# One core's gated delta rule block with an FP4 feed-forward part: weight chunks in homes of their own, part of their quantising on GpSimd, a new order

## The chip, the core and the metric

The kernel runs on one core of a Trainium2 chip. The metric is the device time in microseconds of one launch. The core has five engines that run their own instruction streams and meet at semaphores: TensorE (PE, with its weight loads shown apart as PEld), VectorE (DVE), ScalarE (ACT), GpSimd (POOL) and SyncE (SP), which here issues every DMA.

## What is computed

Two sequences of 4096 rows of 256 values go through one layer: a gated delta rule mixer with 8 heads of 128, a layer norm, a feed-forward part in which both operands of each product are rounded to a 4-bit grid in blocks of 16, and a second layer norm.

```python
qkvz = x @ W_qkvz; ba = x @ W_ba
q, k, v = split(silu(causal_conv4(q k v of qkvz)))
beta = sigmoid(b); g = -exp(A_log) * softplus(a + dt_bias)
core = chunk_gated_delta_rule(l2norm(q), l2norm(k), v, g, beta)   # a state per head, carried from chunk to chunk
h = norm_weight * rmsnorm(core) * silu(z)
x = layernorm(x + h @ W_out)
fp4(a): scale = max|a| over 16 / 6;  grid 0 .5 1 1.5 2 3 4 6 times sign times scale
up, gate = fp4(x) @ fp4(w_up).T, fp4(x) @ fp4(w_gate).T
x = layernorm(x + fp4(silu(gate) * up) @ fp4(w_down).T)
```

w_gate and w_up are 704 x 256, w_down is 256 x 704.

## The kernel before

The rows are taken in 32 tiles, t = 0 to 31, each with 128 rows of both sequences. The loop over tiles is software-pipelined. For each engine `ORDER` holds one string of steps, written out by hand or by a planner: `name.index`, a lag (`+1` works on the next tile, `-1` on the last one) and for TensorE the PSUM bank after the `@`. `program` unrolls a string over the tiles and leaves out what has no tile; steps named in `ONCE` run for tile 0 alone. Each engine works strictly in its order. Semaphores do the rest: `filled` and `emptied` count the steps of a kind that TensorE has put into a bank and that DVE or ACT has taken out, and TensorE waits before it puts a step into a bank until the last step in that bank is emptied.

The steps of a tile that matter here:

- `conv.j` (24 of them, L510): one head's q, k or v columns; ACT scales (`conv`), DVE adds three taps (`tap.m.k`, two heads at a time, L932), and the last tap frees the banks; `silu.m` follows on ACT. `sumsq.s.b` turns heads of k and q, and ACT squares them (L752).
- `gexp`, `gsum`, `decay.g` use ACT's exponential, `silu`, `z`, `gate` its SiLU; a change between them shows as an ACT_TABLE_LOAD.
- `kk`, then on GpSimd `sel`, `ecc`, `unit`, then `first` on DVE, and the chain `P.2, XX.2, ..., P.16, XX.16, P32, X32, P64, X64` that inverts a triangular matrix, each link with a copy on ACT or DVE between (L567, L575).
- `vt`, `ks`, `qs`, `y`, `o`, `ds`: the delta rule of one half; `norm`, `ff`, `gated`, `hT`, `proj.b` (L637): its output, then `ln`, `x1`, `quant_x`, `xq`, `gate`, `up`, `quant_h`, `hq`, `down`, `ln2`, `out` and the store of half b. A quantisation has five parts in `quantise`: parts 0 and 1 find the scale, 2 and 3 the rounding constant, part 4 (three instructions, L358 to L360) adds it, takes it off and multiplies by the scale. For activations parts 0 to 3 are on DVE, part 4 is on GpSimd; all share the scratch tiles `amax`, `qy`, `qm`.

The feed-forward weights come in ten chunks: 0 to 7 are 88 rows x 512 values (w_gate and w_up), 8 and 9 are 128 x 704 (w_down). `wl.c` on SP loads a chunk into one of two homes, the tiles `hh` and `sg`, in turn, once the chunk before last has been turned. `wq.c.0` (parts 0 and 1) and `wq.c.1` (parts 2, 3 and 4) quantise it on DVE. `wt.n` turns it on TensorE and DVE copies it to `wgu` or `wd` (L1141 to L1148). The chunks share `amax`, `qy` and `qm` too, so each goes through the parts after the one before. All of this runs among the steps of tiles 0 and 1.

## Time and profile before

| | us |
|---|---|
| median of 3 runs (3642.92 to 3649.05) | 3645.82 |
| the profiled execution's own time | 3637.63 |
| its span, first to last instruction | 3635.9 |
| TensorE busy | 3419.6 |
| VectorE busy | 2823.7 |
| ScalarE busy | 2390.1 |
| GpSimd busy | 1170.4 |

The page gives busy time by engine and in 40 slices of the span, and the chain of work that ended last. The trace behind it can be asked for a stretch of time, for the waits of one engine and for what ended them, or for single instructions. A busy time is not yet a bound: what counts is which engine is waited for in the stretch in question. The granted TensorE clock of a stretch stands as a share of full speed.

### The profile page before, as it was taken

The page shows a single profiled execution, that of the slowest core. Times are in us where ns is not written, and L with a number is a line of the kernel's source. Part 1 is how long each engine was busy: PE and PEld are TensorE (multiplying, and loading weights), DVE is VectorE, ACT ScalarE, POOL GpSimd, SP SyncE. Part 2 cuts the span into 40 slices and gives each one's busy share as a digit, 9 for nine tenths or more (in the row PEclk, how much of TensorE's full clock was granted, in tenths as well). Part 3 has the DMA queues.
Part 4 walks back from the last instruction along what each step waited for, and adds up shares of the span by engine and source line. Part 5 has one row for each costly group of instructions (what it writes and reads, how often), then busy time and mean ns, then how long its engine had stood idle before and what let it go on. Part 6 is the DMA issues. An engine that isn't in the chain of part 4 may idle for free.

```text
span 3635.9 us, 132712 instructions
## 1 busy us (share of the span) xinstructions
PE 3419.6 (94%) x56652; PEld 2856.4 (79%) x56652; DVE 2823.7 (78%) x7412; ACT 2390.1 (66%) x7297; POOL 1170.4 (32%) x1133
## 2 busy tenths in 40 slices
...
GB/s 95 21 14 14 20 19 16 19 14 14 19 20 16 19 14 14 20 19 16 17 16 14 20 19 16 19 14 14 19 20 16 18 14 14 20 19 16 19 5 6
DMA packets 53047, 67.05 MB, mean 18 GB/s; under 512 B 8168, under 2 KB 35688, under 8 KB 52456
## 3 DMA queue, kind: packets, MB, share of 16 engines
...
## 4 chain that ended last, share of the span: by engine, by line
PE 71%; DVE 14%; ACT 9%; issue 5%; POOL 0%; DMA 0%; SPq 0%; POOLq 0%; DVEq 0%; ACTq 0%
PE bank L510 16%; PE bank L652 8%; PE bank L637 6%; PE bank L535 6%; PE bank L554 5%; PE bank L575 4%; PE bank L567 4%; PE bank L609 4%; ACT XTF L700 3%; PE bank L621 3%; PE bank L615 2%; PE bank L662 2%; ACT XW L700 2%; DVE qk L932 2%; DVE S L1068 2%
## 5 line engine op out<-in xcount | busy, mean ns | idle before, releaser
L510 PE MATMUL bank<-xT,wq 128*128 128x262 f32 x3072 | 826.7, 399 | 30.0 <-ACT gT L700 9.4
L932 DVE SCALAR_TENSOR_TENSOR qk<-bank,cw,qk 128x256 f32<-128x256 f32 x1536 | 652.2, 473 | 144.8 <-ACT qk L700 140.9
L358 POOL TENSOR_TENSOR qy<-qy,qm 128x256 f32<-128x256 f32 (+1 forms) x128 | 154.3, 1205 | 1634.3 <-DVE qm L356 1634.3
L510 PEld LDWEIGHTS bank<-xT,wq 128*128 128x128 f32 x3072 | 551.2, 193 | 152.0 <-issue 41.6
L700 ACT ACTIVATE qk<-bank,cw 128x256 f32<-128x256 f32 x512 | 243.8, 476 | 228.6 <-PE bank L510 223.8
L652 PE MATMUL bank<-wgu,xqT 128*128 128x352 f32 x1024 | 357.8, 478 | 5.7 <-issue 4.8
L932 DVE SCALAR_TENSOR_TENSOR vv<-bank,cw,vv 128x256 f32<-128x256 f32 x768 | 317.3, 473 | 3.6 <-ACT vv L700 1.3
L554 PE MATMUL bank<-qk 128*128 128x128 f32 x2048 | 278.3, 279 | 9.5 <-DVE vv L932 5.6
L554 PEld LDWEIGHTS bank<-qk 128*128 128x128 f32 x2048 | 258.1, 193 | 31.7 <-issue 19.1
L609 PE MATMUL bank<-S,qk 128*128 128x128 f32 x2048 | 277.7, 281 | 3.1 <-issue 2.9
L752 ACT ACTIVATE bank<-bank 128x128 f32<-128x128 f32 x1024 | 272.2, 266 | 9.5 <-PE bank L517 5.5
L637 PE MATMUL bank<-wo,yy 128*128 128x256 f32 x1024 | 236.5, 384 | 25.3 <-DVE vt L1059 24.5
L609 PEld LDWEIGHTS bank<-S,qk 128*128 128x128 f32 x2048 | 248.4, 193 | 14.8 <-ACT zs L765 8.7
L652 PEld LDWEIGHTS bank<-wgu,xqT 128*128 128x128 f32 x1024 | 183.0, 194 | 81.1 <-issue 13.9
L535 PE MATMUL bank<-wq,xT 128*128 128x512 f32 x512 | 241.5, 594 | 0.0
L700 ACT ACTIVATE vv<-bank,cw 128x256 f32<-128x256 f32 x256 | 117.1, 470 | 180.9 <-PE bank L510 180.9
L637 PEld LDWEIGHTS bank<-wo,yy 128*128 128x128 f32 x1024 | 189.3, 190 | 54.4 <-DVE vt L1059 30.2
L700 ACT ACTIVATE vt<-bank,nk 128x128 f32<-128x128 f32 x512 | 145.7, 368 | 130.0 <-PE bank L558 129.9
L575 PEld LDWEIGHTS bank<-W,XX 32*32 32x32 f32 x16384 | 154.2, 104 | 88.8 <-issue 87.3
L765 ACT ACTIVATE zs<-bank 128x512 f32<-128x512 f32 x128 | 75.7, 591 | 189.2 <-PE bank L535 188.8
L575 PE MATMUL bank<-W,XX 32*32 32x32 f32 x16384 | 171.2, 194 | 29.8 <-issue 26.6
L700 ACT ACTIVATE yy<-bank 128x512 f32<-128x512 f32 x256 | 148.2, 592 | 76.4 <-PE bank L637 46.7
...
## 6 DMA issues: line engine op xcount, KB each, us to landing
E<-gate_rows SPq DMA_DIRECT2D x128, 256.0 KB, 3.2
...
gate_rows<-gT SPq DMA_DIRECT2D x32, 8.0 KB, 1.3
...
```

The costliest lines, as they stand in the source:

```text
L358: step(behind().tensor_tensor(y, y, m, ALU.add))
L510: last = pe.matmul(ps[:, 0:NB * (HALO + P)], wq[:, k, col:col + D], xT[:, par, k, :, :], start=(k == 0), stop=(k == CB - 1))
L535: last = pe.matmul(ps[:, :], xT[:, par, k, b, HALO:], wz, start=(k == 0), stop=(k == CB - 1))
L554: last = pe.matmul(ps[:, col(h)], qk[:, par, H + h, b, :], qk[:, par, other + h, b, :], start=True, stop=True)
L567: last = pe.matmul(ps[q, wide(u)], MK[q, u, q], XX[q, 1, u, :], start=True, stop=True)
L575: last = pe.matmul(ps[q, wide(u)], XX[q, 0, u, :], W[q, u, :], start=True, stop=True)
L609: last = pe.matmul(ps[:, col(h)], qk[:, par, first + h, b, :], S[:, b * H + h, :], start=True, stop=True)
L637: last = pe.matmul(ps[:, 0:C], yy[:, h, :], wo[:, h, :], start=(h == 0), stop=(h == H - 1))
L652: last = pe.matmul(ps[:, 0:IH], xqT[:, k, b, :], wgu[:, k, c:c + IH], start=(k == 0), stop=(k == CB - 1))
L700: return act.activation(dst, src, ACT.Copy, **kw)
L752: ins = act.activation(square, square, ACT.Square, accum_out=ss[:, s // 2, b, h:h + 1])
L932: dve.scalar_tensor_tensor(out=a, in0=src[:, :, k:k + P], scalar=cw[:, j, k:k + 1], in1=a, op0=ALU.mult, op1=ALU.add).then_inc(conv_tapped ...
```

## The change

Each chunk gets a home of its own: chunks 0 to 3 lie in `oo` and `yy`, 4 to 7 in `x1pre`, `hqT`, `xqT` and `x1`, 8 in `hh`, 9 in `sg`. SP issues all ten loads inside the first `load` step, two behind each of the four groups of `W_qkvz` and two more ahead of `W_out`, and the `wl` steps are gone. Each chunk has a semaphore of its own. The steps that first write those tiles for real (`qs`, `y`, `proj`, `x1`, `xq`, `hq`) wait until the chunk there has been turned. Part 4 of each chunk becomes a GpSimd step, `wq.c.2`. And all five strings of `ORDER` are written anew, for every tile. Of the strings of TensorE and DVE the diff shows parts.

```diff
@@ -80,46 +80,46 @@
     "PE": """
-        hT.1.0-1@1 ds.1.1-1@2 hT.1.1-1@0 kk.1.0@1 proj.1-1@4 kk.1.1@0 z.0.0@6 wt.6@4 conv.23@2 qs.0.0@6 xT+1@1 ks.0.0@7
-        conv.0+1@0 ba+1@4 P.2@5 conv.1+1@1 z.0.1@4 XX.2@3 conv.2+1@2 wt.7@6 kq.0.0@1 conv.3+1@4 vt.0.0@5 P.4@0
-        conv.4+1@1 conv.5+1@5 conv.6+1@6 XX.4@3 conv.7+1@4 xq.0-1@2 conv.8+1@7 P.8@0 gate.0.0-1@2 conv.9+1@5 vt.0.1@3
...
+        z.0.0@3 conv.22@1 conv.23@2 xT+1@3 ks.0.0@7 ba+1@6 wt.5@0 conv.0+1@3 P.2@5 conv.1+1@4 z.0.1@6 XX.2@1 conv.2+1@0
+        kq.0.0@5 conv.3+1@1 P.4@3 conv.4+1@6 vt.0.0@2 conv.5+1@4 xq.0-1@0 XX.4@3 conv.6+1@1 conv.7+1@3 vt.0.1@0 P.8@5
+        conv.8+1@2 conv.9+1@7 gate.0.0-1@6 XX.8@5 conv.10+1@6 wt.6@4 gate.0.1-1@4 P.16@0 conv.11+1@5 wt.7@1 qs.0.1@0
+        up.0.0-1@1 XX.16@3 up.0.1-1@2 conv.12+1@4 kq.0.1@3 conv.13+1@7 P32@0 gsum+1@6 sumsq.0.0+1@5 wt.8@1 ks.0.1@2
...
     "ACT": """
-        z.1.1-1 conv.22 silu.9 hT.1.0-1 hT.1.1-1 silu.10 z.0.0 conv.23 xT+1 conv.0+1 gexp+1 conv.1+1 silu.11 z.0.1 XX.2
-        silu.0+1 qs.0.0 conv.2+1 conv.3+1 vt.0.0 conv.4+1 conv.5+1 conv.6+1 silu.1+1 XX.4 conv.7+1 conv.8+1 xq.0-1
-        vt.0.1 conv.9+1 XX.8 gate.0.0-1 conv.10+1 qs.0.1 conv.11+1 gate.0.1-1 XX.16 silu.2+1 P32 diag X32.0 X32.1
-        conv.12+1 silu.3+1 P64.0 gsum+1 P64.1 conv.13+1 sumsq.0.0+1 conv.14+1 X64.0 silu.4+1 conv.15+1 y.0.0 y.0.1 X64.1
-        vt.1.0 silu.5+1 silu.6+1 vt.1.1 conv.16+1 norm.0 xq.1-1 conv.17+1 sumsq.0.1+1 hq.0.0-1 gate.1.0-1 sumsq.1.0+1
-        hq.0.1-1 silu.7+1 silu.8+1 sumsq.1.1+1 gate.1.1-1 z.1.0 decay.0+1 sumsq.2.0+1 conv.18+1 hT.0.0 conv.19+1
-        sumsq.2.1+1 hT.0.1 qs.1.0 decay.1+1 decay.2+1 qs.1.1 sumsq.3.0+1 y.1.0 y.1.1 sumsq.3.1+1 hq.1.0-1 norm.1
-        conv.20+1 conv.21+1 hq.1.1-1 decay.3+1""",
+        hq.1.0-2 hq.1.1-2 norm.1-1 z.1.1-1 decay.2 conv.20 hT.1.0-1 hT.1.1-1 decay.3 conv.21 z.0.0 xT+1 qs.0.0 conv.22
+        conv.23 silu.10 gexp+1 conv.0+1 conv.1+1 z.0.1 XX.2 conv.2+1 silu.11 conv.3+1 vt.0.0 conv.4+1 XX.4 xq.0-1
+        conv.5+1 vt.0.1 silu.0+1 gate.0.0-1 silu.1+1 conv.6+1 conv.7+1 silu.2+1 XX.8 conv.8+1 conv.9+1 conv.10+1
+        conv.11+1 qs.0.1 gate.0.1-1 XX.16 conv.12+1 diag conv.13+1 P32 sumsq.0.0+1 X32.0 X32.1 conv.14+1 P64.0 gsum+1
+        X64.0 conv.15+1 P64.1 y.0.0 hq.0.0-1 y.0.1 vt.1.0 silu.3+1 norm.0 xq.1-1 X64.1 silu.4+1 vt.1.1 sumsq.0.1+1
+        gate.1.0-1 silu.5+1 hq.0.1-1 silu.6+1 gate.1.1-1 silu.7+1 sumsq.1.0+1 conv.16+1 conv.17+1 sumsq.1.1+1 decay.0+1
+        qs.1.0 hT.0.0 decay.1+1 z.1.0 hT.0.1 conv.18+1 silu.8+1 conv.19+1 sumsq.2.0+1 qs.1.1 sumsq.2.1+1 sumsq.3.0+1
+        silu.9+1 y.1.0 y.1.1 sumsq.3.1+1""",
     "DVE": """
...
+        wq.7.1 kk.1.0 proj.1-1 kk.1.1 wt.4 first wq.8.0 tap.11.0 gates.0+1 tap.11.1 tap.11.2 P.2 gates.1+1 tap.0.0+1
...
+        quant_h.1.1-1 quant_h.1.2-1 quant_h.1.3-1 kq.1.1 wq.4.1+1 ks.1.1 wt.0+1 tap.9.0+1 tap.9.1+1 down.0-1 ln2.0-1
+        out.0-1 tap.9.2+1 wq.5.0+1 proj.0 ln.0 egn+1 x1.0 quant_x.0.0 o.1.0 norms+1 quant_x.0.1 o.1.1 scan.2+1 wq.5.1+1
+        wt.1+1 kk.0.0+1 quant_x.0.2 norm.1 ds.1.0 kk.0.1+1 gated.1 quant_x.0.3 wq.6.0+1 wq.6.1+1 down.1-1 scan.3+1
+        wt.2+1 ln2.1-1 tap.10.0+1 tap.10.1+1 ds.1.1 wt.3+1 tap.10.2+1 wq.7.0+1""",
...
     "POOL": """
-        rstd.0.1-1 quant_x.0.4-1 quant_h.0.4-1 quant_x.1.4-1 ff.0 kt.1.0 sel.0+1 kt.1.1 quant_h.1.4-1 rstd.1.0-1 sel.1+1
-        sel.2+1 ecc.0+1 ecc.1+1 ecc.2+1 sel.3+1 ff.1 nk+1 unit.0.0+1 rstd.0.0 ecc.3+1 rstd.1.1-1 kt.0.0+1 unit.0.1+1
-        kt.0.1+1 unit.1.0+1 unit.1.1+1""",
+        wq.7.2 rstd.1.1-2 rstd.0.1-1 kt.0.1 wq.8.2 wq.9.2 wq.0.2+1 wq.1.2+1 wq.2.2+1 kt.1.0 quant_h.0.4-1 quant_x.1.4-1
+        kt.1.1 ff.0 wq.3.2+1 wq.4.2+1 quant_h.1.4-1 rstd.1.0-1 sel.0+1 rstd.0.0 sel.1+1 ecc.0+1 ecc.1+1 wq.5.2+1
+        unit.0.0+1 ff.1 nk+1 sel.2+1 quant_x.0.4 wq.6.2+1 ecc.2+1 sel.3+1 kt.0.0+1 ecc.3+1 unit.0.1+1 unit.1.0+1
+        unit.1.1+1""",
     "SP": """
-        wl.0+1 wl.1+1 wl.2 wl.3 wl.4 wl.5 wl.6 wl.7 wl.8 wl.9 gout+1 gin.0+1 gin.1+1 gin.2+1 gin.3+1 store.0-1 store.1-1
-        load+2""",
+        store.0-2 gin.2 gin.3 load+1 store.1-2 gout+1 gin.0+1 gin.1+1""",
@@ -128,7 +128,7 @@
          "y": NB * NG, "o": NB * NG, "ds": NB * NG, "hT": NB * NG, "proj": NB,
          "P": len(LEVELS), "XX": len(LEVELS), "P32": 1, "X32": NB, "P64": NB, "X64": NB,
          "xq": NB, "gate": NB * 2, "up": NB * 2, "hq": NB * 2, "down": NB, "wt": 12}
-ONCE = ("wl", "wq", "wt", "wo")
+ONCE = ("wq", "wt", "wo")
 def place(kind, at):
@@ -384,17 +384,29 @@
         wqkvz_loaded = [sem(f"wqkvz_loaded{i}") for i in range(4)]
         wo_loaded = sem("wo_loaded")
         wo_ready = sem("wo_ready")
-        w_loaded = [sem(f"w_loaded{i}") for i in range(2)]
+        w_loaded = [sem(f"w_loaded{c}") for c in range(10)]
         w_step = sem("w_step")
         nega_exp = sem("nega_exp")
         n_small = 5
         def chunk(c):
-            rows, shape = (WP, [2, C]) if c < 8 else (P, [1, I])
-            cols = shape[0] * shape[1]
-            home = (hh[:, 0:I] if c % 2 == 0 else sg[:, :, :].rearrange("p a c -> p (a c)"))[0:rows, 0:cols]
-            return home, rows, cols
+            rows, cols = (WP, 2 * C) if c < 8 else (P, I)
+            if c < 4:
+                home = (oo, yy)[c // 2][:, c % 2 * G:(c % 2 + 1) * G, :].rearrange("p h c -> p (h c)")
+            elif c < 8:
+                home = (x1pre[:, :, :], hqT[:, 0:G, :], xqT[:, :, :, :].rearrange("p k b c -> p (k b) c"),
+                        x1[:, :, :])[c - 4].rearrange("p a c -> p (a c)")
+            else:
+                home = hh[:, 0:I] if c == 8 else sg[:, :, :].rearrange("p a c -> p (a c)")
+            return home[0:rows, :], rows, cols
+
+        def quantise_weights(eng, hold, c, parts):
+
+            home, rows, cols = chunk(c)
+            step, behind = chain(eng, hold, w_step, 10 * c + min(2 * parts[0], 7))
+            for part in parts:
+                quantise(behind, step, home, qy[0:rows, 0:cols], qm[0:rows, 0:cols], amax[0:rows, :, :], cols, home, part)
         with nc.Block() as block:
             @block.sync
@@ -443,6 +455,14 @@
                                  W_qkvz[k * P:(k + 1) * P, :].rearrange("p (h d) -> p h d", d=HD)[:, :, i * D:(i + 1) * D]
                                  ).then_inc(wqkvz_loaded[i], 16)
+            def weight(c):
+                home, rows, cols = chunk(c)
+                if c < 8:
+                    src = (w_gate, w_up)[c // 4].rearrange("(i p) c -> p i c", p=WP)[:, 2 * (c % 4):2 * (c % 4) + 2, :]
+                    sp.dma_start(home.rearrange("p (i c) -> p i c", i=2), src).then_inc(w_loaded[c], 16)
+                else:
+                    sp.dma_start(home, w_down[(c - 8) * P:(c - 7) * P, :]).then_inc(w_loaded[c], 16)
+
             for t, kind, at, _ in program(ORDER["SP"]):
                 par = t % 2
                 if kind == "load":
@@ -453,6 +473,10 @@
                     if t == 0:
                         for i in range(4):
                             wqkvz(i)
+                            for c in range(2 * i, 2 * i + 2):
+                                weight(c)
+                        for c in (8, 9):
+                            weight(c)
                         sp.dma_start(wo[:, :, :], W_out.rearrange("(h d) c -> d h c", d=D)).then_inc(wo_loaded, 16)
                         sp.dma_start(nw[:, :], norm_weight.rearrange("(d o) -> d o", o=1)).then_inc(wo_loaded, 16)
                 elif kind == "store":
@@ -474,17 +498,6 @@
                     hold.wait_ge(*kt_scaled.at(t - 1, g + 1))
                     sp.dma_start(E[:, g * G:(g + 1) * G, :], gate_rows[par, g * G:(g + 1) * G, :].partition_broadcast(P)
                                  ).then_inc(gates_in[g].sem, 16)
-                elif kind == "wl":
-
-                    c, = at
-                    home, rows, cols = chunk(c)
-                    hold.wait_ge(filled["wt"].sem, max(c - 1, 0))
-                    if c < 8:
-                        src = (w_gate, w_up)[c // 4].rearrange("(i p) c -> p i c", p=WP)[:, 2 * (c % 4):2 * (c % 4) + 2, :]
-                        dst = home.rearrange("p (i c) -> p i c", i=2)
-                    else:
-                        src, dst = w_down[(c - 8) * P:(c - 7) * P, :], home
-                    sp.dma_start(dst, src).then_inc(w_loaded[c % 2], 16)
             for b in range(NB):
                 sp.wait_ge(*stored[b].at(NT - 1, 16))
@@ -823,12 +836,14 @@
                 elif kind == "qs":
                     hold.wait_ge(*egn_ready.at(t, 1))
                     hold.wait_ge(*full(t0, "hT", b0, rest[0]))
+                    hold.wait_ge(*full(0, "wt", 1))
                     for n in range(G):
                         h = rest[0] * G + n
                         u = b * H + h
                         ins = copy(oo[:, h, :], four[:, n, :], scale=eg[:, par, 1, u:u + 1])
                 elif kind == "y":
                     hold.wait_ge(*full(t0, "proj", b0))
+                    hold.wait_ge(*full(0, "wt", 3))
                     ins = copy(yy[:, rest[0] * G:(rest[0] + 1) * G, :], four)
                 elif kind == "hT":
                     hold.wait_ge(*full(t, "o", b, rest[0]))
@@ -843,6 +858,7 @@
                 hold.wait_ge(*full(t, kind, *at))
                 if kind == "xq":
                     hold.wait_ge(*full(t - 1, "up", b, 1))
+                    hold.wait_ge(*full(0, "wt", 6))
                     ins = copy(xqT[:, :, b, :], ps[:, 0:C].rearrange("p (k c) -> p k c", k=CB))
                 elif kind == "gate":
@@ -851,6 +867,7 @@
                     ins = act.activation(sg[:, rest[0], :], ps[:, 0:IH], ACT.Silu)
                 elif kind == "hq":
                     hold.wait_ge(*full(t0, "down", b0))
+                    hold.wait_ge(*full(0, "wt", 5))
                     ins = copy(hqT[:, 3 * rest[0]:3 * rest[0] + 3, :], ps[:, 0:3 * P].rearrange("p (i c) -> p i c", i=3))
                 ins.then_inc(done, 1)
@@ -868,7 +885,9 @@
             hold = Gate(pool)
             for t, kind, at, _ in program(ORDER["POOL"]):
                 par = t % 2
-                if kind == "nk":
+                if kind == "wq":
+                    quantise_weights(pool, hold, at[0], (4,))
+                elif kind == "nk":
                     hold.wait_ge(*ss_read.at(t, 2))
                     hold.wait_ge(*emptied["vt"].at(t - 2, FILLS["vt"]))
                     pool.tensor_tensor(nk[:, par, :], sk[:, par, :], half_pow[:, 0, :], ALU.pow).then_inc(nk_ready.sem, 1)
@@ -1068,6 +1087,7 @@
                         ins = dve.scalar_tensor_tensor(out=s, in0=s, scalar=eg[:, par, 0, u0 + n:u0 + n + 1], in1=four[:, n, :],
                                                        op0=ALU.mult, op1=ALU.add)
                 elif kind == "proj":
+                    hold.wait_ge(*full(0, "wt", 4))
                     ins = dve.tensor_tensor(x1pre[:, b, :], ps[:, 0:C], xin[:, par, b, :], ALU.add)
                 ins.then_inc(emptied[kind].sem, 1)
@@ -1087,6 +1107,7 @@
                     hold.wait_ge(*rstd_ready[0].at(t, b + 1))
                     hold.wait_ge(*stored[b].at(t, 0))
+                    hold.wait_ge(*full(0, "wt", 7))
                     dve.tensor_scalar(x1[:, b, :], x1pre[:, b, :], mv[:, b, 0:1], rstd[:, b:b + 1],
                                       ALU.subtract, ALU.mult).then_inc(x1_ready.sem, 1)
                 elif kind == "quant_x":
@@ -1127,11 +1148,9 @@
                 elif kind == "wq":
                     c, half = at
-                    home, rows, cols = chunk(c)
-                    step, behind = chain(dve, hold, w_step, 10 * c + (4 if half else 0))
-                    hold.wait_ge(w_loaded[c % 2], 16 * (c // 2 + 1))
-                    for part in (2, 3, 4) if half else (0, 1):
-                        quantise(behind, step, home, qy[0:rows, 0:cols], qm[0:rows, 0:cols], amax[0:rows, :, :], cols, home, part)
+                    if half == 0:
+                        hold.wait_ge(w_loaded[c], 16)
+                    quantise_weights(dve, hold, c, (2, 3) if half else (0, 1))
                 elif kind == "wt":
                     n, = at
                     hold.wait_ge(*full(0, "wt", n))
```

## Rows read from the trace of the kernel before

**Rows 1.** the page, busy time and share of the span of each engine

```profile
PE 3419.6 (94%) x56652; PEld 2856.4 (79%) x56652; DVE 2823.7 (78%) x7412; ACT 2390.1 (66%) x7297; POOL 1170.4 (32%) x1133
```

**Rows 2.** chain of waits (start us, us, what): proj.0 of tiles 0, 1, 30

```profile
190.29 3.46 PE bank L637 x16
...
297.59 3.72 PE bank L637 x16
...
3456.54 3.72 PE bank L637 x16
```

**Rows 3.** stretch table of seven whole tiles, 839.19 to 1601.80 us: closing row

```profile
sum 762.61, PE 738.09 PEld 619.11 DVE 604.85 ACT 522.42 POOL 254.66; mean PE 105.44 PEld 88.44 DVE 86.41 ACT 74.63 POOL 36.38
```

**Rows 4.** TensorE waits, 400 to 3200 us (awaited: us, times, longest)

```profile
PE bank L575 <- issue: 21.8, 18, 2.3
PE bank L637 <- DVE vt L1059: 21.2, 26, 0.8
PE bank L567 <- issue: 11.7, 15, 2.2
PE bank L581 <- ACT XW L700: 9.5, 25, 0.4
PE bank L510 <- ACT gT L700: 7.6, 23, 0.4
```

**Rows 5.** start by stretch: length, busy us (count) by engine, clock, DMA share, GB/s

```profile
41.00:66.00 25.00, 8.63 (x41) 6.82 (x39) 24.00 (x50) 9.75 (x35) 0.00 (x0) 0.70 0.22 68
66.00:92.00 26.00, 12.13 (x63) 9.59 (x61) 24.43 (x55) 13.15 (x53) 5.11 (x6) 0.70 0.09 21
92.00:110.80 18.80, 12.14 (x69) 9.81 (x70) 18.23 (x30) 6.44 (x10) 10.90 (x10) 0.86 0.10 30
110.80:150.00 39.20, 32.63 (x1175) 26.26 (x1176) 36.80 (x96) 18.10 (x43) 0.00 (x0) 0.89 0.05 13
```

**Rows 6.** timeline of TensorE at 110 us: P.2 of tile 0

```profile
110.79 1.93 PE L567 MATMUL bank<-XX,MK 32*32 32x32 f32 x128 [5.53 <-DVE XX L1013]
```

**Rows 7.** timeline of VectorE: part 4 (512 wide), a tap, part 4 (704 wide)

```profile
55.34 0.69 DVE L358 TENSOR_TENSOR qy<-qy,qm 88x512 f32<-88x512 f32 x1
...
56.78 0.69 DVE L360 TENSOR_TENSOR sg<-qy,amax 88x512 f32<-88x512 f32 x1
57.39 0.87 DVE L932 SCALAR_TENSOR_TENSOR vv<-bank,cw,vv 128x256 f32<-128x256 f32 x2
...
153.28 0.89 DVE L360 TENSOR_TENSOR sg<-qy,amax 128x704 f32<-128x704 f32 x1
```

**Rows 8.** GpSimd's groups by form: count | busy us, mean ns | idle before

```profile
L358 POOL TENSOR_TENSOR qy<-qy,qm 128x704 f32<-128x704 f32 x64 | 107.5, 1679 | 975.7 <-DVE qm L356 975.7
L874 POOL TENSOR_TENSOR nk<-sk,half_pow 128x16 f32<-128x16 f32 x32 | 93.2, 2912 | 0.0
L360 POOL TENSOR_TENSOR hh<-qy,amax 128x704 f32<-128x704 f32 x64 | 88.8, 1388 | 5.0
```

**Rows 9.** timeline of a steady tile: GpSimd and VectorE side by side

```profile
1045.60 1.05 POOL L896 TENSOR_TENSOR kT<-kT,E 128x512 f32<-128x512 f32 x1
...
1045.74 0.95 DVE L349 TENSOR_SCALAR amax<-amax 128x44 f32<-128x44 f32 x1
```

**Rows 10.** ScalarE's groups, 400 to 3200 us: table loads, two of five groups

```profile
L707 ACT ACT_TABLE_LOAD x51 | 65.4, 1283 | 0.9
...
L718 ACT ACT_TABLE_LOAD x25 | 32.1, 1283 | 0.4
```

**Rows 11.** timeline of ScalarE around the table load ahead of gsum

```profile
1019.41 1.28 ACT L756 ACT_TABLE_LOAD   x1
1020.71 0.20 ACT L756 ACTIVATE eg<-bank 128x32 f32<-128x32 f32 x1
```

**Rows 12.** chain of waits, end: proj.1 and xq.0 of the last tile

```profile
3573.40 3.71 PE bank L637 x16
...
3582.45 0.67 PE bank L646 x2
```

More of the change, by code:

```diff
@@ L82 @@
     "PE": """
-        ds.1.0-1@1 conv.20@7 conv.21@3 hq.1.1-2@6 kk.0.0@5 wt.4@2 z.1.1-1@0 kk.0.1@1 down.1-2@4 conv.22@3 wt.5@7
-        hT.1.0-1@1 ds.1.1-1@2 hT.1.1-1@0 kk.1.0@1 proj.1-1@4 kk.1.1@0 z.0.0@6 wt.6@4 conv.23@2 qs.0.0@6 xT+1@1 ks.0.0@7
-        conv.0+1@0 ba+1@4 P.2@5 conv.1+1@1 z.0.1@4 XX.2@3 conv.2+1@2 wt.7@6 kq.0.0@1 conv.3+1@4 vt.0.0@5 P.4@0
-        conv.4+1@1 conv.5+1@5 conv.6+1@6 XX.4@3 conv.7+1@4 xq.0-1@2 conv.8+1@7 P.8@0 gate.0.0-1@2 conv.9+1@5 vt.0.1@3
-        XX.8@0 qs.0.1@6 conv.10+1@4 conv.11+1@2 P.16@1 gate.0.1-1@6 wt.8@6 up.0.0-1@3 XX.16@5 up.0.1-1@0 wt.9@1 P32@7
```

33 lines of the change are left out of this document (15 added, 18 removed).

## The prediction

> **What bounds the kernel now.** I read the page first, then the chain of waits, then the stretch tables, then TensorE's waits. TensorE is busy for 94% of the span, no other engine above 78% [rows 1]. So the question by stage is what TensorE waits for.
>
> In the steady part the chain shows proj.0 at 297.59 (tile 1) and at 3456.54 (tile 30) [rows 2]: 3158.95 us for 29 tiles, 108.93 us each. Seven whole tiles hold 105.44 us of TensorE each, of 108.94; VectorE has 86.41 and ScalarE 74.63 [rows 3]. TensorE is the bound, with 3.5 us a tile to be won at most. From 400 to 3200 us (25.7 tiles) its longest waits are "issue" in the 32x32 products, 21.8 + 11.7 us, which no other engine ends, and three that one does: the first instruction of proj.0 on the `vt` of ks.1.1, 21.2 us; P32 on ScalarE's `XW`, 9.5; a conv on `gT`, 7.6 [rows 4]. The three make 38.3 us, 1.5 a tile. An order alone can win that, or lose as much.
>
> The start is another matter. From 41 to 150 us VectorE is busy 103.5 of 109 us and TensorE 65.5; ahead of P.2 TensorE has 32.9 of 69.8, and P.2 itself comes after 5.53 us of idling for `first` on VectorE [rows 5, 6]. There VectorE is the bound, and what it carries beside tile 0 is the weights. proj.0 of tile 0 starts at 190.29 [rows 2].
>
> **The weights' part 4 leaves VectorE.** A 512-wide chunk spends 0.69 us three times on it, from 55.34 to 57.47: 2.13 us. A 704-wide one spends 0.89 three times, with the gaps 2.74 [rows 7]. Eight and two chunks: 17.0 + 5.5 = 22.5 us of VectorE, all in a stretch where it is the bound.
>
> **It lands on GpSimd, inside a chain.** There the 704-wide form takes 1.68 + 1.68 + 1.39 = 4.75 us (L359 is the same operation as L358); by columns the 512-wide one is 4.75 x 512 / 704 = 3.45 us, an estimate [rows 8]. All chunks share `amax`, `qy` and `qm`, so part 0 of the next waits on VectorE's queue until GpSimd is through, and everything behind it on VectorE waits too: the taps, and behind these TensorE's banks. The order puts other steps between. A tap takes 0.87 us [rows 7]. Before wq.3.0 stand three taps, 2.6 us: 0.9 short. Before wq.5.0 a copy and three taps: 0.4 short. Before wq.6.0 only wt.1 and two kk, while wq.5.2 stands behind ecc.0 and ecc.1: about 3 short. Before wq.7.0 there is more, but wq.6.2 stands behind unit.0.0, sel.2 and nk, the last alone 2.91 us [rows 8]: about 1.5. Together 6 us.
>
> The two engines also get in each other's way: a VectorE instruction of 44 columns begun at 1045.74 took 0.95 us and ended at 1046.69, with GpSimd's kT product (1045.60 + 1.05 = 1046.65) [rows 9]. I take 2 us for that, since most of what lies beside part 4 is taps, which read a bank. So P.2 comes 17 - 6 - 2 = 9 us earlier. After it come the two 704-wide chunks: 5.5 us of VectorE, TensorE now 32.6 of 39.2 us [rows 5]; I take 4. The start gives -13 us. Its ends: -22.5 if every wait is hidden, and if none is, GpSimd's 8 x 3.45 + 2 x 4.75 = 37.1 us replace 22.5 on VectorE, +15.
>
> The Trainium skill (SBUF — State Buffer, "Who interferes with whom") says that VectorE and GpSimd share one pair of ports under an exclusive lock, which a VectorE instruction with two SBUF inputs or in a two-port mode needs, and that the loser waits for the whole instruction. By that rule each of the 30 new GpSimd instructions can stop VectorE for its full length, the 37 us just named; rows 9 agree with it as to the lock.
>
> **The loads.** They give nothing of their own: from 41 to 66 us VectorE had 24.0 of 25 us busy [rows 5], so it was not waiting for data. SP's ten issues move ahead of W_out, and eight of them among W_qkvz; the k, v and z columns come later by two, four and six issues. The first conv needs q only, and the gate rows leave SP long after. I take 0, between 0 and +2. The six added waits on `wt` cost 0: in TensorE's order wt.4 stands before qs.0.0, wt.7 before y and wt.11 before proj.0 of tile 0, and later tiles pass them without an instruction.
>
> **The steady order.** What can go: y.1.0 now takes the bank of ks.1.1, with down.0 and proj.0 between (0.82 a tile); between XX.16 and P32 stand up, conv, kq, conv and not one gate step (0.37); gsum's bank goes to hq.0.0, after X64.0 and conv.15 (0.30) [rows 4]. What can come: P64.0, P64.1 and X64.0 follow X32 with one conv between, while ScalarE has sumsq.0.0 and both X32 first; ds.0.1 takes the bank of sumsq.0.1, which ScalarE reaches only after norm.0, silu.4 and vt.1.1; up.0.1 takes the bank of conv.8, and tap.4.2, which frees it, is late because ScalarE now takes gate.0.0 ahead of conv.6 to conv.9. No row shows these three; the nearest are the waits of the same kind, 0.30 to 0.82. I take 0.5 each, 1.5 a tile, which is what goes. Sum 0, between -1.5 a tile (all hidden) and the +2.6 named next.
>
> ScalarE gets more to do. Before, the five groups of table loads, two of which are shown (51 and 25 loads), hold 153 in 25.7 tiles, 6 a tile [rows 10]: gexp, gsum, and decay.0 to decay.3 in one go. In the new string z.1.0 and silu.8 stand between decay.1 and decay.2: four visits to the exponential, 8 loads, +2 x 1.28 = 2.57 us a tile. ScalarE's 108.94 - 74.63 = 34 us of idling [rows 3] hides it; with that cover gone it costs up to 2.57 x 29 = 75 us.
>
> The row itself: the load at 1019.41 lasts 1.28, and the next activation starts at 1020.71, 0.02 us behind it [rows 11]. The Trainium skill (ScalarE: Activation LUTs, "What ACT_TABLE_LOAD costs") puts 1283 ns of load and about 1380 ns of drain on each switch. By that the two loads would be 5.3 us of ScalarE a tile; the row shows the load but not the drain, so the sum keeps to the row.
>
> **The end.** TensorE finishes proj.1 of the last tile at 3577.11 and starts xq.0 at 3582.45 [rows 12], since quant_x.0.1 to 0.3 come after proj.1 on VectorE. In the new string they come before it: 5.3 us go. They stand ahead of o.1.1 and gated.1, which gives about 1.3 back. -4, between -5.3 and 0.
>
> **Sum.** 3637.63 - 13 + 0 + 0 - 4 = 3620.6 us for an execution like the profiled one. The median of the runs shown, 3645.82, lies 8.2 us above it, so 3645.8 - 17 = 3629. A difference under 0.2%, 7.3 us, I call no change; about what a measurement of this kernel can tell.
>
> **Rivals.** (a) The new steady order does remove its waits: of 1.5 us a tile 1.2 go, x 29 = 35 us, 3594. For it: the three sites above are plainly loosened. Against: three others are tightened. (b) Slower: ScalarE comes late in each tile, in the stretch from gsum to ds.0.1, and its two more table loads reach TensorE. If one of them does, 1.28 x 29 = 37 us, 3645.8 - 17 + 37 = 3666. It decides from (17 + 7.3) / 29 = 0.84 us a tile. For it: tighter banks; against: 31% idle. (c) The start gains nothing, as GpSimd's chain takes the place of VectorE's load (by the lock of rows 9, and with the skill's rule in full): 3645.8 - 4 = 3642, no change. Against: GpSimd is idle from 41 to 66 us [rows 5].
>
> **How the numbers follow.** Forecast 0.43, (a) 0.17, (b) 0.24, (c) 0.14, other 0.02. The forecast's own range is 3612 to 3642. Faster: 0.37 + 0.17 + 0.03 = 0.57. Same: 0.06 + 0.11 + 0.01 = 0.18. Slower: 0.25. The range 3588 to 3668 reaches through most of (a) and (b) and leaves out some 0.17.
>
> **What would show it.** Right: P.2 of tile 0 near 102 us and its proj.0 near 177; VectorE busy 22 us less up to 150 us, GpSimd 37 us more; proj.0 to proj.0 still 109 us; no wait on `vt` L1059 ahead of proj; 8 table loads a tile; xq.0 of the last tile right behind proj.1. Wrong: P.2 still near 110 us, with VectorE idle behind GpSimd's L360; or a distance per tile off by more than 0.3 us, with waits for ScalarE's L752 or XW.

## The result, and the profile after

The changed kernel takes 3590.28 us (3581.63 to 3594.61), the kernel before beside it 3644.37: ratio 0.986, 95% interval 0.984 to 0.988. That is 54 us off where I forecast 17, near the time of rival (a), 3594. The page of the changed kernel, busy time and share of each engine:

```profile
PE 3415.6 (95%) x56652; PEld 2862.8 (80%) x56652; DVE 2792.6 (78%) x7382; ACT 2458.3 (69%) x7361; POOL 1229.6 (34%) x1163
```

VectorE has 31 us less than in [rows 1] and GpSimd 59 more; the 30 instructions that changed places are in the counts. TensorE's work is the same 3416 us in a shorter span. Where the time went is in its chain of waits (start, us, what), at proj.0 of tiles 0, 1, 30 and 31 and proj.1 of tile 31:

```profile
175.34 5.41 PE bank L650 x16
285.04 3.46 PE bank L650 x16
...
3414.35 3.46 PE bank L650 x16
3512.34 3.45 PE bank L650 x16
3529.41 3.69 PE bank L650 x16
```

Against [rows 2], the span being 3583.9 instead of 3635.9 us: 12.6 us are won up to proj.0 of tile 1 (15.0 up to that of tile 0), 29.6 in the 29 tiles from there to tile 30 (107.91 a tile for 108.93), and 9.8 behind that. My terms were 13, 0 and 4. TensorE's waits from 400 to 3200 us (awaited: us, times, longest):

```profile
PE bank L588 <- issue: 21.5, 18, 2.2
PE bank L580 <- issue: 13.3, 18, 1.9
PE bank L523 <- issue: 9.1, 6, 2.3
PE bank L515 <- ACT zs L778: 6.6, 26, 0.3
```

The three waits on another engine of [rows 4], 1.5 us a tile, are gone; one of 0.25 has come, before xT, whose bank ScalarE has first to empty of z.0.0. None of the three sites that I had priced at 0.5 each shows one. The new wait stands behind a table load:

```profile
1064.75 1.28 ACT L778 ACT_TABLE_LOAD   x1 [6.37 <-PE bank L548]
1066.05 0.60 ACT L778 ACTIVATE zs<-bank 128x512 f32<-128x512 f32 x1
1066.70 0.66 PE L515 MATMUL bank<-cst,xin 128*128 128x128 f32 x4 [0.25 <-ACT zs L778]
```

In the new string z.0.0 follows `decay.3` and a scaling, so its SiLU needs a load; before, it followed `silu.10` and needed none. ScalarE idles 6.37 us in front of the load, not behind it: the load begins only when the bank of z.0.0 is full, and its 1.28 us are more than the 0.25 of the wait. By these rows one table load does reach TensorE, for 0.25 us a tile. ScalarE's table loads in that stretch, five groups (count | busy, mean ns | idle before), of which the first two and the last:

```profile
L778 ACT ACT_TABLE_LOAD x78 | 100.1, 1283 | 199.4 <-PE bank L548 198.9
L731 ACT ACT_TABLE_LOAD x52 | 66.7, 1283 | 1.0
...
L720 ACT ACT_TABLE_LOAD x26 | 33.4, 1283 | 0.5
```

They are 208, 8 a tile, as forecast from [rows 10]. Last, the start (length, busy us of PE, PEld, DVE, ACT, POOL, clock, DMA share, GB/s) and P.2 of tile 0:

```profile
41.00:66.00 25.00, 13.56 (x69) 10.80 (x69) 21.40 (x51) 21.39 (x74) 13.59 (x11) 0.84 0.16 54
66.00:92.00 26.00, 15.69 (x77) 13.53 (x77) 21.07 (x40) 8.57 (x26) 22.62 (x20) 0.71 0.00 0
```

```profile
101.84 1.67 PE L580 MATMUL bank<-XX,MK 32*32 32x32 f32 x106 [5.58 <-DVE XX L1032]
```

GpSimd now has 36 of 51 us where it had 5 [rows 5]. P.2 comes 8.95 us earlier than in [rows 6]; I had said 9. One sign that I had named did not come: up to 150 us VectorE is busy 114.11 us for 122.00 before, 8 less and not 22. It is some 9 us further on in its work by then, and its instructions take longer beside GpSimd (below).

### The profile page after: what moved, and what is told of

Same layout as the page of the kernel before. It is cut to its first block, busy times and chain, and to the rows that moved or that the text cites. A ratio compares the mean times of both kernels' runs of the same rounds, so it can differ in the third digit from the quotient of the medians.

```text
span 3583.9 us, 132932 instructions
## 1 busy us (share of the span) xinstructions
PE 3415.6 (95%) x56652; PEld 2862.8 (80%) x56652; DVE 2792.6 (78%) x7382; ACT 2458.3 (69%) x7361; POOL 1229.6 (34%) x1163
## 4 chain that ended last, share of the span: by engine, by line
PE 90%; issue 4%; DVE 3%; ACT 2%; POOL 2%; DMA 0%; SPq 0%; POOLq 0%; ACTq 0%; DVEq 0%
PE bank L523 18%; PE bank L665 9%; PE bank L622 6%; PE bank L567 6%; PE bank L650 6%; PE bank L548 6%; PE bank L580 4%; PE bank L675 4%; PE bank L588 4%; PE bank L628 3%; PE bank L634 3%; PE bank L640 3%; PE bank L530 3%; PE bank L609 2%; PE bank L615 2%
## 5 line engine op out<-in xcount | busy, mean ns | idle before, releaser
L358 POOL TENSOR_TENSOR qy<-qy,qm 128x704 f32<-128x704 f32 (+2 forms) x138 | 167.8, 1216 | 1055.1 <-DVE qm L356 1055.1
L933 POOL TENSOR_TENSOR rstd<-var,half_pow 128x1 f32<-128x1 f32 x128 | 71.6, 560 | 1057.6 <-DVE var L1099 1055.7
L951 DVE SCALAR_TENSOR_TENSOR vv<-bank,cw,vv 128x256 f32<-128x256 f32 x768 | 324.5, 474 | 78.8 <-ACT vv L713 78.8
L665 PE MATMUL bank<-wgu,xqT 128*128 128x352 f32 x1024 | 348.8, 469 | 2.9 <-issue 1.9
L713 ACT ACTIVATE qk<-bank,cw 128x256 f32<-128x256 f32 x512 | 232.6, 477 | 172.7 <-PE bank L523 171.9
L622 PE MATMUL bank<-S,qk 128*128 128x128 f32 x2048 | 268.0, 276 | 1.9 <-issue 0.8
L580 PEld LDWEIGHTS bank<-XX,MK 32*32 32x32 f32 x16384 | 157.0, 105 | 75.8 <-issue 73.9
```

Of the source, the lines that this page charges most:

```text
L358: step(behind().tensor_tensor(y, y, m, ALU.add))
L580: last = pe.matmul(ps[q, wide(u)], MK[q, u, q], XX[q, 1, u, :], start=True, stop=True)
L622: last = pe.matmul(ps[:, col(h)], qk[:, par, first + h, b, :], S[:, b * H + h, :], start=True, stop=True)
L665: last = pe.matmul(ps[:, 0:IH], xqT[:, k, b, :], wgu[:, k, c:c + IH], start=(k == 0), stop=(k == CB - 1))
L713: return act.activation(dst, src, ACT.Copy, **kw)
L951: dve.scalar_tensor_tensor(out=a, in0=src[:, :, k:k + P], scalar=cw[:, j, k:k + 1], in1=a, op0=ALU.mult, op1=ALU.add).then_inc(conv_tapped ...
```

## Experiments

Each is timed against the kernel before on its own chip. The table has the start of proj.0 in three tiles from the chain of each profiled execution, and what follows from it. Three kernels with the same steady order (e7, e10, e13) give 107.23, 107.48 and 107.49 us a tile, so 0.25 is about what a distance per tile is good for. The times of one kernel spread more: the 17 of the kernel before beside e8 run from 3622.81 to 3648.95. For what an edit is worth the ratio of the medians stands beside the distance, which is from one execution.

| kernel | ratio (95%) | tile 0 | tile 1 | tile 30 | per tile | span |
|---|---|---|---|---|---|---|
| before | 1 | 190.29 | 297.59 | 3456.54 | 108.93 | 3635.9 |
| changed | 0.986 (0.984 to 0.988) | 175.34 | 285.04 | 3414.35 | 107.91 | 3583.9 |
| e1_homes | 0.9992 (0.998 to 1.0005) | 191.04 | 298.95 | 3457.09 | 108.90 | 3631.9 |
| e2_offload | 1.0051 (1.0036 to 1.0067) | 206.75 | 314.49 | 3472.07 | 108.88 | 3649.7 |
| e3_part4_dve | 0.9895 (0.9877 to 0.9913) | 189.21 | 298.48 | 3427.56 | 107.90 | 3594.8 |
| e4_y_first | 1.0405 (1.0388 to 1.0423) | 194.93 | 308.40 | 3611.03 | 113.88 | 3791.1 |
| e8_proj_bank | 0.9919 (0.9897 to 0.9941) | 190.05 | 297.41 | 3420.64 | 107.70 | 3599.6 |
| e9_bank_and_p32 | 0.9971 (0.9955 to 0.9987) | 201.62 | 309.42 | 3449.55 | 108.28 | 3629.5 |
| e14_end | 0.9978 (0.9964 to 0.9992) | 202.44 | 307.99 | 3454.09 | 108.49 | 3630.4 |
| e5_more_tables | 1.0087 (1.0067 to 1.0108) | 178.85 | 292.15 | 3494.14 | 110.41 | 3661.4 |
| e12_tables_at_gexp | 0.9912 (0.9886 to 0.9938) | 176.41 | 290.98 | 3437.40 | 108.50 | 3605.2 |
| e7_xt_bank0 | 0.9814 (0.9791 to 0.9838) | 174.40 | 283.50 | 3393.18 | 107.23 | 3559.7 |
| e10_chunk7_dve | 0.9803 (0.9775 to 0.983) | 174.11 | 282.66 | 3399.71 | 107.48 | 3568.7 |
| e13_two_scales | 0.9809 (0.9782 to 0.9837) | 174.23 | 283.27 | 3400.51 | 107.49 | 3566.2 |

**Homes and loads alone.** The changed kernel with every string of before, less the wl steps, and

```diff
-            quantise_weights(dve, hold, c, (2, 3) if half else (0, 1))
+            quantise_weights(dve, hold, c, (2, 3, 4) if half else (0, 1))
```

> The changed kernel with the order of the kernel before put back on every engine (only the wl steps of the sync queue are gone, as the loads are now all begun at once) and with part 4 of the weights' quantising back on VectorE: homes and loads alone. If the loads are worth nothing of their own, as I forecast, TensorE's start moves by less than 1 us and the time is that of the kernel before, 3644 us, within 4. Rival: VectorE did wait for weights somewhere between 19 and 150 us, and the early loads give a part of the 13 to 15 us by which proj.0 of tile 0 and 1 came earlier: then proj.0 of tile 0 lies well ahead of 190.3 and the time at 3632 to 3640.

3637.51 against 3641.07: the interval holds 1. The homes and the early loads are worth nothing by themselves.

**The offload under the old order.** The same, with part 4 on GpSimd and its steps put into the old string:

```diff
-        ff.0 kt.1.0 sel.0+1 kt.1.1 quant_h.1.4-1 ...
+        wq.0.2+1 wq.1.2+1 ff.0 kt.1.0 wq.2.2+1 sel.0+1 wq.3.2+1 kt.1.1 quant_h.1.4-1 ...
```

> The same, and part 4 of every chunk on GpSimd, with each wq.c.2 put into GpSimd's string of the kernel before where it has least to stand behind; every other string as in the kernel before. It does the one part that I held to be the whole gain of the start. If the offload earns the start by itself: proj.0 of tile 0 some 10 to 15 us ahead of 190.3, the distance per tile 108.9 us as before, the time 3631 to 3635. Rival (c): VectorE's queue waits for GpSimd in the chain over amax, qy and qm, and without an order made for it the start gains nothing or loses (proj.0 of tile 0 at 188 to 205, time 3642 to 3660). Either way the steady part must not move, if its gain belongs to the order alone.

3658.59: 18 us slower than before, proj.0 of tile 0 15.7 us later than in e1, the distance per tile as in e1. VectorE's waits from 40 to 110 us, the four groups that matter:

```profile
DVE amax L346 <- POOL yy L360: 9.3, 2, 5.4
DVE amax L346 <- POOL oo L360: 6.3, 2, 3.9
DVE amax L346 <- POOL x1pre L360: 3.9, 1, 3.9
DVE amax L346 <- POOL hqT L360: 2.3, 1, 2.3
```

21.8 us of waiting for GpSimd's last instruction of the chunk before, in exchange for the 22.5 taken off VectorE. This is the chain of rival (c), as bad as the end that I gave it (+15).

**The new order without the offload.**

```diff
-            quantise_weights(dve, hold, c, (2, 3) if half else (0, 1))
+            quantise_weights(dve, hold, c, (2, 3, 4) if half else (0, 1))
```

and the ten wq steps taken out of GpSimd's string.

> The changed kernel, its new order kept on every engine, with part 4 back on VectorE (the wq.c.2 steps are gone from GpSimd's string). If the gain is the sum of a start that the offload earns (some 13 us) and of an order that earns the rest (29.7 us in 29 tiles, 9.8 at the end), the distance per tile stays at 107.9 us, proj.0 of tile 0 goes from 175.3 back to about 188 and the time is 3590 + 13 = 3603. Rival: the new order carries the start too, then 3590 to 3595 here; or the offload carries more than I think, then above 3610.

3598.48, ratio 0.9895; the changed kernel's 0.986 is lower by 0.0035, or 13 us; the two intervals touch, so the rows of the start carry this. P.2 of tile 0 is at 111.04, so the offload moved it by 9.2, and proj.0 by 13.9. The distance per tile and the end belong to the order. The same edit thus costs 15.7 us up to proj.0 in the one order and gains 13.9 in the other.

**One wait of the old order, by moving a step.**

```diff
-        qs.1.1@7 y.1.0@5 proj.0@2 y.1.1@6 sumsq.3.1+1@2 ...
+        qs.1.1@7 y.1.0@5 y.1.1@6 proj.0@2 sumsq.3.1+1@2 ...
```

> The kernel before with one step of TensorE's string moved: y.1.1 ahead of proj.0, so that the wait of proj.0 for the bank that ks.1.1 frees on VectorE (21.2 us in 26 tiles, 0.82 each) has work in front of it. Theory: TensorE is the bound and a dependency wait taken away is won in full, 0.8 x 31 = 25 us, so 3619 us and a distance of 108.1 us per tile. Rival: the time only moves on, to the next wait (y.1.1 itself for the state, or o.1.0 and o.1.1 for y), because the tile is held by the chain over the state from ks through proj, and the distance stays at 108.9, the time at 3644.

3787.4: 146 us slower. Neither number came. Timeline of TensorE in a steady tile, and the stretches around it (same columns as above):

```profile
1105.28 1.16 PE L615 MATMUL bank<-vt,XTF 128*128 128x128 f32 x8 [3.24 <-ACT bank L752]
1106.27 5.31 PE L637 MATMUL bank<-wo,yy 128*128 128x256 f32 x16
```

```profile
1102.00:1105.30 3.30, 0.06 (x2) 0.02 (x1) 2.24 (x9) 3.19 (x14) 3.22 (x5) 1.00 0.00 0
1105.30:1109.30 4.00, 4.00 (x16) 3.39 (x17) 0.00 (x0) 0.00 (x0) 0.34 (x1) 0.64 0.00 0
```

The wait of 0.82 is gone, but y.1.1's bank 6 is that of sumsq.3.0, which ScalarE reads late: 3.24 us in its place. And behind such a wait the granted clock was 0.64 over 4 us, so part of them at 1.2 GHz, and proj.0 took 5.31 us, where the timeline of e8 has 3.62. The rise per tile, 4.95, is more than the waits alone: from 400 to 3200 us TensorE idles 2.95 us a tile longer, and is busy 2.0 us longer with the same work, at a granted clock of 0.98 where it was 1.00.

**The same wait, by changing a bank.**

```diff
-        qs.1.1@7 y.1.0@5 proj.0@2 y.1.1@6 ...
+        qs.1.1@7 y.1.0@5 proj.0@4 y.1.1@6 ...
```

> The kernel before with one bank number changed: proj.0 goes into bank 4 (last read by ScalarE for hT.0.1, long done) instead of bank 2, which ks.1.1 has only just filled and VectorE has to empty first. No step is moved, so unlike the swap of y.1.1 nothing new comes up for ScalarE's queue. If a dependency wait of TensorE is worth its own length: 0.82 x 31 = 25 us off, 108.1 us per tile, 3616 against 3641. Rival: the wait is taken up elsewhere in the tile, 108.9 per tile and no change.

3601.05 against 3627.59: 26.5 us off by one digit, as expected. The wait for `vt` is gone from the list. The timelines of TensorE in a steady tile, the kernel before first, then e8, show y.1.0, proj.0, y.1.1 and sumsq.3.1:

```profile
944.04 1.06 PE L615 MATMUL bank<-vt,XTF 128*128 128x128 f32 x8
945.92 3.72 PE L637 MATMUL bank<-wo,yy 128*128 128x256 f32 x16 [0.83 <-DVE vt L1059]
949.48 1.05 PE L615 MATMUL bank<-vt,XTF 128*128 128x128 f32 x8
950.37 0.60 PE L517 MATMUL bank<-cst,qk 128*128 128x128 f32 x4
```

```profile
943.16 1.06 PE L615 MATMUL bank<-vt,XTF 128*128 128x128 f32 x8
944.06 3.62 PE L637 MATMUL bank<-wo,yy 128*128 128x256 f32 x16
947.51 1.11 PE L615 MATMUL bank<-vt,XTF 128*128 128x128 f32 x8
948.46 0.60 PE L517 MATMUL bank<-cst,qk 128*128 128x128 f32 x4
```

From the first to the fourth start it is 6.33 us before and 5.30 in e8: 1.03, that is the wait and 0.2 us beside it. The distance falls by 1.23, the rest being within the 0.25; by the ratio it is 29 us, 0.95 a tile. This one edit gives the steady part about as much as the whole new order.

**And P32's wait.** e8, and

```diff
-        ... wt.9@1 P32@7 ks.0.1@1 conv.12+1@6 gsum+1@5
+        ... wt.9@1 ks.0.1@1 P32@7 conv.12+1@6 gsum+1@5
```

> The same, and ks.0.1 set ahead of P32 in TensorE's string, so that P32's wait for ScalarE's XW (0.37 a tile) has work in front of it. If waits add up: another 0.37 x 31 = 11 us off, 107.75 us per tile, about 3605: with two small edits of the old order as much as the whole new order gave in the steady part (1.02 a tile). Rival: as the swap of y.1.1 did, the moved step brings a wait of its own (ks.0.1 for what VectorE and ScalarE hold in bank 1), and the time stays at that of the bank change alone or rises above it.

3619.49: worse than the bank alone. The work was taken from behind P32, so the next step stands bare. From 400 to 3200 us P32's wait has given way to one of X32 (L596), twice as long as the 9.5 us of [rows 4]:

```profile
PE bank L596 <- ACT XW L700: 20.4, 25, 0.9
```

**The end term.** e8, and in VectorE's string

```diff
-        ... quant_x.0.0-1 out.1-2 ... wq.8.0 quant_x.0.1-1 P.2 ... wo quant_x.0.2-1 quant_x.0.3-1 P.4
+        ... quant_x.0.0-1 quant_x.0.1-1 quant_x.0.2-1 quant_x.0.3-1 out.1-2 ... wq.8.0 P.2 ... wo P.4
```

> The kernel before with proj.0 in bank 4 (3601 on the scale of the kernel before at 3628, ratio 0.992), and quant_x.0.1 to quant_x.0.3 moved in VectorE's string to right behind quant_x.0.0, ahead of proj.1, as the new order has them. It is the end term by itself. If that step is worth what the profile of the run with bank 4 says: TensorE idles 5.36 us behind proj.1 of the last tile for POOL's qy there; it goes, xq.0 follows proj.1, and the time is 5 us less (ratio 0.990 to 0.991), with 107.7 us per tile as before. Rival: the three parts, now ahead of o.1's and proj.1's work on VectorE in every tile, cost the steady part more than that (over 0.2 us a tile), and the time stays or rises.

3625.8. The rival won: the distance per tile rises by 0.8, most of it a wait for the next tile's input that e8 does not have,

```profile
PE bank L502 <- DMA xin<-in_L_attn_x_dram: 17.6, 26, 1.0
```

and xq.0 of the last tile still waits 4.30 us for POOL's `qy`, where e8 has 5.36. Both e9 and e14 also lose some 12 us ahead of proj.0 of tile 0, with the granted clock low; whether the moved steps brought that about is not shown. From 150 to 170 us, e8 first, then e14, TensorE busy all the time in both:

```profile
150.00:170.00 20.00, 20.00 (x255) 17.96 (x255) 12.44 (x27) 17.71 (x43) 0.00 (x0) 0.91 0.09 29
```

```profile
150.00:170.00 20.00, 19.98 (x248) 17.72 (x249) 9.61 (x20) 11.25 (x25) 0.00 (x0) 0.50 0.05 15
```

The granted clock stood at the lower level, 1.2 GHz, for all of e14's 20 us, and for all of e9's. It is not in every execution: the profiled one of e9 is the longest of its twelve, 3631.23 us at a mean granted clock of 0.975, and the shortest took 3607.36 at 0.983. So e9 and e14 are judged here by the distance per tile, 0.58 and 0.79 above e8, 17 and 23 us in 29 tiles; the ratios lie 19 and 21 us above that of e8, which agrees.

**The two table loads once more.** The changed kernel and, behind decay.1 on ScalarE:

```diff
+                    if g == 1:
+                        act.activation(spare[:, 0:1], ones[:, 0:1], ACT.Silu)
+                        act.activation(spare[:, 1:2], ones[:, 0:1], ACT.Exp)
```

> The changed kernel with two activations on a spare tile behind decay.1 on ScalarE (a silu, an exp), which cost it two more table loads a tile, 2.57 us, 10 instead of 8. It does once more what I counted against the change in rival (b), the 2.57 us a tile. If ScalarE's idle time covers them, as I forecast for the first two: 0 to +3 us, 3590 to 3593 (ratio to before about 0.986). If they reach TensorE: 2.57 x 31 = 80 us more, 3670; one of them, 40 us.

3663.18, ratio 1.0087: +2.50 us a tile, all of the 2.57. My cover theory fails here. The wait is for z.1.0, which stands right behind (its L782 is the changed kernel's L778; 400 to 3200 us):

```profile
PE bank L531 <- ACT zs L782: 43.9, 25, 1.8
```

A second new wait, of proj for ScalarE's `oo`, has 9.5 us in 26 times.

ScalarE's 30 us of idling a tile lie elsewhere. The changed kernel's steady tile by slices of 9 us (fourth figure ACT):

```profile
1058.00:1067.00 9.00, 8.75 (x45) 6.78 (x44) 7.42 (x16) 2.37 (x5) 6.69 (x10) 1.00 0.10 29
...
1076.00:1085.00 9.00, 9.00 (x293) 7.58 (x292) 7.43 (x22) 4.73 (x13) 0.00 (x0) 1.00 0.01 4
1085.00:1094.00 9.00, 8.83 (x290) 6.59 (x292) 5.32 (x15) 5.12 (x14) 0.39 (x1) 1.00 0.06 18
...
1103.00:1112.00 9.00, 8.87 (x224) 7.61 (x223) 8.39 (x21) 8.75 (x24) 3.81 (x3) 1.00 0.02 4
...
1130.00:1139.00 9.00, 9.00 (x54) 7.16 (x53) 7.86 (x16) 8.94 (x28) 0.00 (x0) 1.00 0.01 2
```

decay.1 runs at 1030.41, one tile on at 1135.95: in the slice where ScalarE is busy 8.94 of 9 us, with 8.12 in the next. gexp runs at 1071.58, ahead of slices with 4.73 and 5.12. Hence the next run.

**The same two loads behind gexp.**

```diff
                     act.activation(sm[:, 4, :], sm[:, 1, :], ACT.Exp, scale=-1.0).then_inc(gate_exp.sem, 1)
+                    act.activation(spare[:, 0:1], ones[:, 0:1], ACT.Silu)
+                    act.activation(spare[:, 1:2], ones[:, 0:1], ACT.Exp)
```

> The changed kernel with the same spare silu and exp as in the run with more table loads, but behind gexp instead of behind decay.1. There, behind decay.1, they cost 2.50 us a tile in full. Theory: what hides a table load is ScalarE's idle time at its place, not the mean of the tile; behind gexp ScalarE has more of it (4.3 to 2.0 of 9 us in the slices before conv.0 to conv.5), so most of the 2.57 us is hidden and the time is 3590 to 3610 on the scale of the kernel before at 3644 (ratio 0.986 to 0.991). Rival: ScalarE's queue is as tight everywhere that TensorE waits for it, then + 75 to 80 us again (ratio 1.007).

3607.79, ratio 0.9912: +0.59 a tile instead of +2.50. The loads are the same; the place decides.

**The wait that the new order brought.**

```diff
-        z.0.0@3 conv.22@1 conv.23@2 xT+1@3 ks.0.0@7 ...
+        z.0.0@3 conv.22@1 conv.23@2 xT+1@0 ks.0.0@7 ...
```

> The changed kernel with xT in bank 0 instead of bank 3, which ScalarE has to empty of z.0.0 first: the one dependency wait that TensorE has left in the steady part, 0.25 us a tile. If it goes: 0.25 x 31 = 8 us off, 107.65 us per tile, 3582. Rival: xT+1 then waits for wt.5's or conv.0's turn in bank 0 and nothing changes, 3590.

3562.2 against 3627.59, ratio 0.9814: the fastest kernel of the study together with the two that build on it, and some 17 us under the changed kernel. The wait is gone, and the distance falls by 0.4 to 0.7 (by the three profiles with this order), more than its 0.25. How much of that is the wait's is open: with the 0.25 of noise, 0.4 hardly stands apart from it, and the waits by "issue" from 400 to 3200 us, 50.0 us in the changed kernel, sum to 43.2, 49.3 and 46.6 in e7, e10 and e13.

**The chain over the shared scales.** e7, with a second tile for the scales of chunks 1, 3, 5 and 7, a step counter for each parity, and the wait for the chunk before moved:

```diff
+            if c and parts[0] == (2 if c < 9 else 0):
+                hold.wait_ge(w_step[(c - 1) % 2], 10 * ((c - 1) // 2 + 1))
+            a = amax1 if c in (1, 3, 5, 7) else amax
```

> The changed kernel with xT in bank 0, and a second small tile for the scales of the odd weight chunks up to 7, so that parts 0 and 1 of the next chunk (1.5 us of VectorE) no longer wait for GpSimd's part 4 of the chunk before; only part 2, which writes qy, still does. In the profile of the changed kernel VectorE idles 5.2 us behind GpSimd's last part 4 instruction ahead of the maximum of the next chunk. If these waits are what the chain costs: 3 to 5 us of them go, P.2 of tile 0 at 97 to 99 instead of 101.8, and proj.0 of tile 0 at 170 to 172 instead of 174.4. Rival: the wait only moves to part 2 (qy), or VectorE is held by the other engine's use of the memory port instead, and nothing is won.

Nothing won: P.2 at 101.02 (e7: 101.11), proj.0 at 174.23. Yet the waits behind L360, 5.2 us of the start in e7 and in the changed kernel, are all gone. The timeline of both engines shows where they went:

```profile
85.44 0.67 DVE L346 TENSOR_REDUCE amax<-x 88x32 f32<-88x512 f32 x1
86.08 1.04 POOL L911 TENSOR_TENSOR E<-E,cc 128x512 f32<-128x512 f32 x1
86.14 1.64 DVE L347 TENSOR_SCALAR amax<-amax 88x32 f32<-88x32 f32 x1
87.07 0.64 POOL L903 TENSOR_SCALAR_AFFINE_SELECT E<-E 128x512 f32<-128x512 f32 x1
```

L347, 0.18 us when alone, takes 1.64 and ends at 87.78, with GpSimd's second instruction (87.71). Over chunks 2 to 7 L347 sums to 4.80 us where e7 has 1.97; another 1.4 are new waits for ScalarE and a DMA. L347 ends with GpSimd's instruction beside it elsewhere too (at 51.30 with L360 at 51.27, at 59.88 with 59.85). The wait at the semaphore has become one beside GpSimd's instructions, which I read as the memory port.

**One chunk back on VectorE.** e7, with chunk 7's part 4 on VectorE again:

```diff
-        wq.7.2 rstd.1.1-2 rstd.0.1-1 ...
+        rstd.1.1-2 rstd.0.1-1 ...
-            quantise_weights(dve, hold, c, (2, 3) if half else (0, 1))
+            quantise_weights(dve, hold, c, ((2, 3, 4) if c == 7 else (2, 3)) if half else (0, 1))
```

> The changed kernel with xT in bank 0, and part 4 of weight chunk 7 alone back on VectorE, ahead of the instruction group `first` whose four products took 6.34 us beside GpSimd's chunk 7 (2.83 us in the kernel before). VectorE gets 2.1 us more ahead of P.2 of tile 0. If GpSimd's part 4 is what stretched `first`, it falls back to 3 to 4 us and P.2 and proj.0 of tile 0 come 0.5 to 1.5 us earlier than in the run with bank 0 alone (174.4); the time is 3562 or just under, on the scale of the kernel before at 3628. Rival: `first` is long for another reason, then P.2 and proj.0 come 2 us later.

The group `first`, in the changed kernel and here:

```profile
94.60 6.34 DVE L1029 TENSOR_TENSOR XX<-MK,cst 32x512 f32<-32x512 f32 x4 [0.30 <-POOL MK L921]
```

```profile
96.46 3.67 DVE L1029 TENSOR_TENSOR XX<-MK,cst 32x512 f32<-32x512 f32 x4 [0.31 <-POOL MK L921]
```

It falls by 2.67, VectorE carries 2.1 more ahead of it, P.2 is at 101.39 and proj.0 at 174.11: 0.3 earlier than e7, where I had hoped for 0.5 to 1.5. For this chunk the offload gives nothing.

## Why the prediction was right or wrong

**The step that failed** is the steady order: "I take 0.5 each, 1.5 a tile, which is what goes. Sum 0". It measured -1.02 a tile, -29.6 us, and with it the gain was 54 us where I forecast 17. What goes was read rightly: all three waits of [rows 4] went. What comes was not: the three tightened sites cost nothing. I had taken the price of sites that wait for sites of which only the strings said that they might. That is the mechanism of rival (a), to which I gave 0.17. The sum from the rows: 1.5 a tile gone and 0.25 come, which is 1.24 won, against 1.02 measured, apart by no more than a distance is good for. A wait is also worth a little more than its length (0.82 and 1.03 in e8).

**The start** came out as worked: P.2 9 us earlier and proj.0 15, by e3 9.2 and 13.9 of it through the offload. But two of its terms were off and hidden by the sum, so the 9 is in part luck. The chain's waits, forecast 6, measured 5.2. The port, forecast 2, holds more: `first` alone takes 6.34 us for the 2.82 of the kernel before, though 5.15 also in e3, where GpSimd's other work lies beside it. And up to P.2 VectorE is busy 73.63 us in the changed kernel and 86.54 in e3: 12.9 less, where 17.0 were moved, so about 4 came back where I had taken 2. And by e13 the two terms are in the main one cost: with the waits gone, longer instructions and new waits took most of their time.

The Trainium skill (SBUF — State Buffer, "Who interferes with whom") has it that VectorE's tensor_scalar in a two-port mode and tensor_tensor with two SBUF inputs contend with GpSimd (the second kind with its reads of SBUF), while tensor_reduce doesn't. The traces agree beside GpSimd's instructions over 512 columns: L347 goes from 0.18 to 1.64 and `first` from 2.82 to 6.34, and the reduction L346 took 0.67 beside L360. They don't beside `nk` (last section), where both kinds kept their times. The 37 us that I had read out of the rule did not come: for that such an instruction of VectorE would have to stand beside every new one of GpSimd, and taps, which read a bank, kept their 0.42 us beside L358 and L359 (e13 at 83.04: 1.27 for three).

**Loads and homes** at 0: right, e1. **Rival (c)**, that the start gains nothing, did not happen, but e2 shows that it was close: without the reordering, and with the places in GpSimd's string that I chose for it, the offload loses 15.7 us.

**ScalarE's cover.** The 8 loads a tile were right, but the reason that I gave, that ScalarE's idle time hides them, does not hold. I set 2.57 us against 34 us of idling in the whole tile. e5 and e12 show that the next two loads cost 2.50 or 0.59 by where they stand, and ahead of z.0.0 the 6.37 us of idling lie in front of the load, where they hide nothing. Rival (b)'s mechanism is real, and the one new wait of the steady part is a small case of it. What the change's own two loads cost in all was not isolated; that I could put them at 0 was in part luck.

**The end**: -4 forecast, -9.8 measured. Of these 3.3 lie from tile 30 to 31 and 6.5 behind proj.0 of tile 31. The row that I had named is right (xq.0 follows proj.1 at once, timeline of TensorE in the changed kernel):

```profile
3529.41 3.69 PE L650 MATMUL bank<-wo,yy 128*128 128x256 f32 x16 [0.78 <-ACT yy L713]
3532.94 0.38 PE L659 MATMUL bank<-cst,qy 128*128 128x128 f32 x2
3533.79 5.00 PE L665 MATMUL bank<-wgu,xqT 128*128 128x352 f32 x16 [0.47 <-ACT xqT L713]
```

The cause that I gave isn't enough: e14 moves just these parts and wins 1.1 of the 5.4 us. By the strings, the new order also sets ln.0 and x1.0 right behind proj.0, where before more than a dozen steps stood between; that this is the rest was not tried. TensorE also runs gate and up in 5.00 us at a granted clock of 1.00, which took 6.70 at 0.74 behind the wait of 5.37: 1.7 us that I had not counted.
